# Attention scores of two heads side by side in 64-row halves of the TensorE array

### Which function is being tuned?

```python
x = x * s1[:, None, :]
x = (x - mu) * rsqrt(var + 1e-5)
q = heads(einsum('bsh,oh->bso', x, q_weight) * q_dc[:, None, :])     # 16 heads of 16
k = heads(einsum('bsh,oh->bso', x, k_weight) * k_dc[:, None, :])
v_flat = einsum('bsh,oh->bso', x, v_weight) * v_dc[:, None, :] * s2[:, None, :]
attn = softmax(einsum('bhqd,bhkd->bhqk', q, k) * 16 ** -0.5)
out = einsum('bhqk,bhkd->bhqd', attn, heads(v_flat))
y = einsum('bsh,oh->bso', out, w_weight) * w_dc + einsum('bsh,oh->bso', v_flat, u_weight) * u_dc
# logits = y @ Wr; top 2 of 8 experts, capacity 2560 each
h = silu(einsum('ecd,edf->ecf', xe, W1)) * einsum('ecd,edf->ecf', xe, W3)
ye = einsum('ecf,efd->ecd', h, W2)
out = x + scatter_add(tokens, weights * ye)
```

### Which lines change?

Queries and keys are kept in two fp32r parts instead of three bf16 parts, so a head's stack has three part products of 16 rows (48 rows) and two rows for the maximum, and is loaded into one 64-row half of the partitions; the other half holds a second head. Scores and shifted scores of two heads are issued as matmuls on the two halves, into two PSUM banks held as one tile; there is one such tile for scores and one for shifted scores, where there were two of one bank. VectorE takes the maxima of two heads, and ScalarE their exponentials, in one instruction. The slot is a loop over 8 pairs plus a lag of 2, with the other work put to new turns. GpSimd's steps that made the second and third part, and VectorE's that made the third part of the maxima, are gone. The maxima rows take four transfers instead of three, a half of the stacks eight instead of nine, and the copy of x to the output is made from SBUF instead of DRAM.

```diff
-KS = HD * 6
-KM = KS + 3
-LAG = 4
+KS = HD * 3
+KM = KS + 2
+ROW_TILE = P // 2
+PAIRS_QK = H // 2
+HALF = PAIRS_QK // C
+Q_ROWS = ((0, 2, 0), (2, 1, 0))
+K_ROWS = ((0, 1, 0), (1, 2, 0))
+STACK_LOADS = 2 * (len(Q_ROWS) + len(K_ROWS))
+LAG = 2
...
-        qst = [sb_attention(f"qst{p}", [P, H, S], BF16) for p in (0, 1)]
+        qst = [sb_attention(f"qst{p}", [P, PAIRS_QK, S], F32R) for p in (0, 1)]
...
-        sc_ps = banks[2:4]
-        st_ps = banks[4:6]
+        sc_ps = ctx.enter_context(nc.psum_tensor("scores", [P, 2, 512], F32))
+        st_ps = ctx.enter_context(nc.psum_tensor("shifted", [P, 2, 512], F32))
...
-            def scores(t, p, h):
...
-                pe.wait_ge(s_drained, (t * H + (h - 1)).value)
-                for c in range(C):
-                    ins = pe.matmul(sc_ps[h % 2][:, c * S:(c + 1) * S], qst[p][0:KS, h, c * P:(c + 1) * P],
-                                    kst[p][0:KS, h, :], start=True, stop=True)
+            def scores(t, p, g):
...
+                pe.wait_ge(s_drained, (t * PAIRS_QK + g).value)
+                for c in range(C):
+                    for a in (0, 1):
+                        rows = slice(a * ROW_TILE, a * ROW_TILE + KS)
+                        ins = pe.matmul(sc_ps[:, a, c * S:(c + 1) * S], qst[p][rows, g, c * P:(c + 1) * P],
+                                        kst[p][rows, g, :], start=True, stop=True)
...
-                pe.wait_ge(p_ready, (t * H + (h - 1 if h >= 2 else 0)).value)
-                for c in range(C):
-                    ins = pe.matmul(st_ps[h % 2][:, c * S:(c + 1) * S], kst[p][:, h, c * P:(c + 1) * P],
-                                    qst[p][:, h, :], start=True, stop=True)
+                pe.wait_ge(p_ready, (t * PAIRS_QK + g).value)
+                for c in range(C):
+                    for a in (0, 1):
+                        rows = slice(a * ROW_TILE, a * ROW_TILE + KM)
+                        ins = pe.matmul(st_ps[:, a, c * S:(c + 1) * S], kst[p][rows, g, c * P:(c + 1) * P],
+                                        qst[p][rows, g, :], start=True, stop=True)
...
-                dve.tensor_reduce(mx[:, :, h], sc_ps[h % 2][:, :].rearrange("p (c k) -> p c k", c=C), AX.X, ALU.max)\
+                dve.tensor_reduce(mx[:, :, :, g].rearrange("p c a -> p a c"),
+                                  sc_ps[:, :, :].rearrange("p a (c k) -> p a c k", c=C), AX.X, ALU.max)\
...
-                act.activation(probs[h % 8][:, :, :], st_ps[h % 2][:, :].rearrange("p (c q) -> p c q", c=C),
-                               ACT.Exp).then_inc(p_ready, 1)
+                act.activation(probs_pair[g % 4][:, :, :, :].rearrange("p a c q -> p a (c q)"), st_ps[:, :, :], ACT.Exp)\
+                    .then_inc(p_ready, 1)
...
-            def minus_max_small(t, p):
-
-                dve.wait_ge(drained[BANK["maxT"]], uses("maxT", t).value)
-                dve.tensor_copy(nm[:, 1, :], nrest[:, :]).then_inc(n2_ready, 1)
-                dve.wait_ge(n2_ready, (t + 1).value)
-                dve.tensor_tensor(nm[:, 2, :], nrest[:, :], nm[:, 1, :], ALU.subtract).then_inc(n3_ready, 1)
...
             def slot(s, p):
-                for i in range(H + LAG):
...
+                for g in range(PAIRS_QK + LAG):
+                    if g < PAIRS_QK and has(s, 1):
+                        scores(s + 1, 1 - p, g)
+                    if g >= LAG and has(s, 0):
+                        shifted(s, p, g - LAG)
...
+                    if g in (4, 6, 8) and has(s, 0):
+                        values(s, p, (g - 4) // 2)
...
+                    if g == 4 and has(s, -1):
+                        d_w(s - 1, 1 - p)
+                    if g == 5 and has(s, -1):
+                        d_lg(s - 1, 1 - p)
+                        d_y(s - 1, 1 - p)
...
+                    if g == 8 and has(s, 1):
+                        max_t(s + 1, 1 - p)
```

More of the change, by code:

```diff
@@ L167, in adaln_moe @@
         xT_lo = sb_attention("xT_lo", [P, C, S], F32R)
[L168 to L171, removed]
+        qparts = sb_attention("qparts", [P, C, 2, S], F32R)
+        kparts = sb_attention("kparts", [P, C, 2, S], F32R)
         vT = [sb_attention(f"vT{p}", [P, C, S]) for p in (0, 1)]
         vaug = [sb_attention(f"vaug{p}", [P, C, H, VW]) for p in (0, 1)]
-        qst = [sb_attention(f"qst{p}", [P, H, S], BF16) for p in (0, 1)]
[L175 to L179, removed]
+        qst = [sb_attention(f"qst{p}", [P, PAIRS_QK, S], F32R) for p in (0, 1)]
+        kst = [sb_attention(f"kst{p}", [P, PAIRS_QK, S], F32R) for p in (0, 1)]
+        mx = sb_attention("mx", [P, C, 2, PAIRS_QK])
+        nm = sb_attention("nm", [H, 2, S], F32R)
+        probs_pair = [sb_attention(f"probs{n}", [P, 2, C, S]) for n in range(4)]
+        probs = [probs_pair[n // 2][:, n % 2, :, :] for n in range(8)]
         wload = probs
@@ L227, in adaln_moe @@
         ye = sb("ye", [P, JT, D])
-        banks = [pb(f"bank{n}") for n in range(8)]
-        gen = banks[0:2]
-        sc_ps = banks[2:4]
-        st_ps = banks[4:6]
-        o_ps = banks[6:8]
+        gen = [pb(f"bank{n}") for n in (0, 1)]
+        sc_ps = ctx.enter_context(nc.psum_tensor("scores", [P, 2, 512], F32))
+        st_ps = ctx.enter_context(nc.psum_tensor("shifted", [P, 2, 512], F32))
+        o_ps = [pb(f"bank{n}") for n in (6, 7)]
+        banks = gen + [sc_ps[:, n, :] for n in (0, 1)] + [st_ps[:, n, :] for n in (0, 1)] + o_ps
         gen3 = [g[:, :].rearrange("p (c n) -> p c n", c=C) for g in gen]
@@ L384, in store_parts @@
             def store_parts(t, p):
[L386 to L389, removed]
+                for n, (use, parts) in enumerate((("q", qparts), ("k", kparts))):
+                    met = ahead(sp, uses(use, t))
+                    sp.wait_ge(const_ready, CONSTANTS)
+                    sp.wait_ge(drained[BANK[use]], met)
+                    sp.dma_start(parts_rows[n, p].rearrange("c n m s -> m c n s"), parts[:, :, :, :].bitcast(F32))\
                         .then_inc(parts_out[n], 16)
@@ L397, in load_stack @@
                 sp.wait_ge(parts_out[1], (t * 16 + 16).value)
[L399 to L407, removed]
+                sp.wait_ge(t_filled, ((t - 2) * PAIRS_QK + HALF * (half + 1)).value)
+                for n, st, runs in ((0, qst, Q_ROWS), (1, kst, K_ROWS)):
+                    for a in (0, 1):
+                        for row, count, part in runs:
+                            src = parts_rows[n, p, half, part:part + count]\
+                                .rearrange("n (d a g) s -> a (n d) (g s)", a=2, g=HALF)[a]
+                            at_row = a * ROW_TILE + row * HD
+                            sp.dma_start(st[p][at_row:at_row + count * HD, half * HALF:(half + 1) * HALF, :].bitcast(F32)
+                                         .rearrange("r g s -> r (g s)"), src).then_inc(stack_in[half][p], 16)
             def max_rows(t, p):
-                met = ahead(sp, t + 1)
+                met = ahead(sp, uses("maxT", t))
                 sp.wait_ge(const_ready, CONSTANTS)
[L412 to L415, removed]
+                sp.wait_ge(drained[BANK["maxT"]], met)
+                sp.wait_ge(t_filled, ((t - 1) * PAIRS_QK).value)
+                for a in (0, 1):
+                    for n in (0, 1):
+                        row = a * ROW_TILE + KS + n
+                        sp.dma_start(qst[p][row:row + 1, :, :].bitcast(F32),
+                                     nm[a * PAIRS_QK:(a + 1) * PAIRS_QK, n, :].bitcast(F32)).then_inc(nm_in, 16)
             def store_y(t, p):
@@ L431, in load_expert, with copy_x @@
                     .then_inc(w_raw_in, 16)
+            def copy_x(t, p):
+                met = ahead(sp, t * 16 + (32 - 16 * p))
+                sp.wait_ge(const_ready, CONSTANTS)
+                sp.wait_ge(x_in[p], met)
+                sp.dma_start(out[bass.ds(t.value, 1), :, :].rearrange("b (c p) d -> p (b c) d", p=P), x_tok[p][:, :, :])\
+                    .then_inc(out_is_x, 16)
             def pro():
@@ L435, in pro @@
                 load_x(Count(1), 1)
+                copy_x(Count(0), 0)
+                copy_x(Count(1), 1)
+                sp.wait_ge(rows_ready, 4)
                 store_parts(Count(0), 0)
@@ L528, in inverse_root @@
                 pool.tensor_tensor(rstd[:, :], var[:, :], minus_half[:, 0:C], ALU.pow).then_inc(rstd_ready, 1)
[L530 to L541, removed]
             def enter(t, p):
@@ L796, in _ @@
             for p in (0, 1):
-                dve.memset(kst[p][KS:P, :, :], 0.0).then_inc(rows_zero, 1)
+                for a in (0, 1):
+                    half_tile = a * ROW_TILE + ROW_TILE // 2
+                    dve.memset(kst[p][half_tile:half_tile + ROW_TILE // 2, :, :].bitcast(F32), 1.0)\
+                        .then_inc(rows_ready, 1)
             dve.wait_ge(const_ready, CONSTANTS)
@@ L813, in _ @@
                     if n in (WQ, WK):
-                        dst = wT[n][:, c, :].rearrange("p (k d h) -> p k h d", k=C, d=HD)
```

(129 more changed lines are left out.)

122 lines of the change are left out of this document (44 added, 78 removed).

### What did one profiled run look like?

One profiled execution on the slowest core, in us unless ns is written; L12 is line 12 of the kernel. 1 busy time (PEld: TensorE's weight loads), 2 busy tenths in 40 slices (PEclk: granted clock), 3 DMA queues, 4 the chain that ended last, 5 costly groups with the idle time before them and its releaser, 6 DMA issues.

```text
span 2327.8 us, 43007 instructions
## 1 busy us (share of the span) xinstructions
PE 2184.6 (94%) x14976; PEld 1807.3 (78%) x14976; DVE 1247.3 (54%) x3029; ACT 975.2 (42%) x1882; POOL 765.7 (33%) x706
## 2 busy tenths in 40 slices
PE   4799999999999983999999999999999999999997
PEld 4566777677777762888888888888888888888886
DVE  6777878888888872344344344343443433443342
ACT  1355555655655652333333333333333333333331
POOL 4233333333333322232322322332333333233232
PEclk9899999999999996999999999999999999999998
DMA  2466676677666653113113122112112112121110
GB/s 68 128 122 133 125 132 134 126 126 134 132 129 134 134 134 76 23 30 78 27 28 80 33 28 73 28 27 74 28 26 71 28 26 71 28 28 20 28 27 9
DMA packets 148416, 168.07 MB, mean 72 GB/s; under 512 B 30194, under 2 KB 127228, under 8 KB 147776
## 3 DMA queue, kind: packets, MB, share of 16 engines
q1 hardware_dynamic: 112144, 132.25, 26.8%
q0 software_dynamic: 36144, 34.09, 9.5%
HBM read 118.99 MB, written 63.21 MB: 78 GB/s over the span
## 4 chain that ended last, share of the span: by engine, by line
PE 73%; DMA 8%; DVE 5%; issue 5%; SPq 4%; POOL 2%; ACT 2%; DVEq 0%; POOLq 0%; ACTq 0%
PE bank L1231 18%; PE bank L1233 18%; PE bank L1232 18%; PE bank L1238 5%; PE bank L1299 4%; DMA kst<-parts_rows 4%; PE bank L1270 3%; PE bank L1287 2%; SPq L406 2%; PE bank L1408 2%; DVE mx L902 2%; POOL out_x L594 1%; SPq L415 1%; DMA out_x<-ye,tab 1%; PE bank L1226 1%
## 5 line engine op out<-in xcount | busy, mean ns | idle before, releaser
L1164 DVE TENSOR_TENSOR hid<-sg,bank 128x512 f32<-128x512 f32 x320 | 220.2, 688 | 757.4 <-ACT sg L767 757.4
L1231 PE MATMUL bank<-xeT_hi,w_lo 128*128 128x512 f32 x1280 | 500.4, 391 | 4.7 <-issue 3.3
L1233 PE MATMUL bank<-xeT_hi,w_hi 128*128 128x512 f32 x1280 | 502.0, 392 | 0.0
L1232 PE MATMUL bank<-xeT_lo,w_hi 128*128 128x512 f32 x1280 | 501.7, 392 | 0.0
L594 POOL DMA_INDIRECT out_x<-ye,tab x160 | 252.1, 1576 | 719.4 <-ACT ye L780 615.3
L767 ACT ACTIVATE sg<-bank 128x512 f32<-128x512 f32 x320 | 191.5, 598 | 551.2 <-PE bank L1233 551.2
L670 ACT ACTIVATE probs<-bank 128x512 f32<-128x512 f32 x512 | 297.9, 604 | 223.0 <-PE bank L1287 220.7
L902 DVE TENSOR_REDUCE mx<-bank 128x2 f32<-128x512 f32 x512 | 343.5, 688 | 65.3 <-PE bank L1270 50.3
L1231 PE MATMUL bank<-w_hi,hid_lo 128*128 128x256 f32 x1280 | 362.7, 283 | 0.2 <-DVE hid_lo L1154 0.2
L1232 PE MATMUL bank<-w_lo,hid_hi 128*128 128x256 f32 x1280 | 359.2, 281 | 0.0
L1233 PE MATMUL bank<-w_hi,hid_hi 128*128 128x256 f32 x1280 | 359.2, 281 | 0.0
(11 more groups left out here) (158 smaller groups left out, 2928.7 us busy)
## 6 DMA issues: line engine op xcount, KB each, us to landing
kst<-parts_rows SPq DMA_DIRECT2D x384, 64.0 KB, 2.6
w_raw<-in_L_ffn_W SPq DMA_DIRECT2D x24, 1024.0 KB, 7.2
parts_rows<-qparts SPq DMA_DIRECT2D x32, 384.0 KB, 4.7
parts_rows<-kparts SPq DMA_DIRECT2D x32, 384.0 KB, 3.9
qst<-parts_rows SPq DMA_DIRECT2D x64, 192.0 KB, 3.0
x_tok<-in_x SPq DMA_DIRECT2D x32, 256.0 KB, 7.4
qst<-parts_rows SPq DMA_DIRECT2D x64, 128.0 KB, 3.1
out_x<-in_x SPq DMA_DIRECT2D x32, 256.0 KB, 7.6
```

The costliest lines, as they stand in the source:

```text
L1164: dve.tensor_tensor(hid[f % 2][:, :], sg[f % 2][:, :], banks[4 + f % 2][:, :], ALU.mult)\
L1231: pe.matmul(dst, st_lo, mv_hi, start=start, stop=False)
L1232: pe.matmul(dst, st_hi, mv_lo, start=False, stop=False)
L1233: return pe.matmul(dst, st_hi, mv_hi, start=False, stop=stop)
```

### How long did it take before?

| | before |
|---|---|
| median of 3 runs (lowest to highest) | 2333.29 us (2331.46 to 2333.44) |
| span of the profiled execution | 2327.8 us |
| TensorE matmul busy | 2184.6 us, 94% |
| VectorE busy | 1247.3 us, 54% |
| ScalarE busy | 975.2 us, 42% |
| GpSimd busy | 765.7 us, 33% |
| DMA | 168.07 MB, mean 72 GB/s |

### What did the forecast say?

Two nearly equal bounds were seen on a 25.4 us batch: TensorE's back-to-back work and the stack-load loop. First stretch unchanged, second 0.7 us longer: +22 us over 32 batches, less 5 at the start, gives 2350 us, range 2275 to 2415.

### Did it help?

Slower: a run takes 3.8% more time than it did.

| | before | after |
|---|---|---|
| median (lowest to highest) | 2332.38 us (2326.04 to 2333.44, 4 runs) | 2419.93 us (2406.55 to 2426.34, 4 runs) |
| ratio, with its 95% interval | 1 | 1.0384 (1.0361 to 1.0407) |
| span of the profiled execution | 2327.8 us | 2404.9 us (its own time 2406.55) |
| start of the first and the last exponential of the attention | 83.4 and 886.0 us | 87.0 and 968.3 us |
| first up-projection of the experts to the end | 1392.2 us | 1389.7 us |

The change made the kernel 3.8% slower, and all of it is in the attention loop: from the first to the last exponential it takes 881.3 us instead of 802.6, 78.7 us more, while the span grows by 77.1 us. Every engine is busy for less time than before.

What follows compares the result with a forecast made beforehand.

Steps and rivals of the forecast that it cites:

- the second grows about 0.7 us net: Attention batch, from the scores behind the stack loads to the next transpose: 0.7 us longer, additions less savings.
- 0.6 us before the logits: Second stretch of a batch: TensorE was to wait 0.6 us ahead of the logits for longer pair instructions.
- 0.7 us before the seventh shifted pair: Second stretch of a batch: TensorE was to wait 0.7 us ahead of the seventh shifted pair.
- the third values group: Attention batch: this group of values matmuls moves ahead of the transpose of the maxima, 1.0 us.
- the matmul gain: Scores and shifted scores: half their matmul time goes if the halves run at once, 3.5 us a batch at most.
- sixteen more changes of tiling: TensorE in a batch: if a change of tiling makes the next scores take 0.32 instead of 0.22 us, about 1.6 us.
- the first stretch stays with the transfer: Attention batch, from the transpose of the maxima to the scores behind the stack loads: length unchanged, set by the transfer.
- a shorter start: Start of the kernel: 5 us less, set against the 22 us added by 32 batches.
- the loop it had drawn: Attention batch: transpose, VectorE steps, sync queue issuing maxima rows and stacks, 5.95 us transfer, TensorE until next transpose; about 25.3 us.

### Why was the prediction wrong?

The prediction was 2350 us, in a range from 2275 to 2415; measured were 2419.93. Slower was right, but the loss is 3.8% where 0.7% was forecast.

**The main cause.** From the first to the last exponential TensorE stands idle for 124.3 us instead of 43.2, while its matmuls are busy for 757.0 us instead of 759.4; the loop takes 78.7 us longer. TensorE waits because the loop of half as many turns puts steps that depend on one another into the same turn or the next, and one score tile and one shifted tile leave nothing to bridge a late step. The run that shows it moved the dependent steps one turn apart and kept the single tiles: the loss fell from 3.84% to 1.00%. In the order of the change, remedies for the tiles bring much less: 2.9% are left with maxima over half the keys, 3.1% with each head's bank released by itself. That the second buffer matters in an order made for it is shown too: in the kernel before, only making TensorE wait until both heads of a pair are emptied cost 4.1%. That this equals the loss of the change is chance, as the time is lost at another place: there the part of a batch ahead of the scores behind the stack loads grew by 2.0 us, in the change the part from those scores on by 1.7. With one buffer, whatever holds up VectorE or ScalarE reaches TensorE at the next pair; with the halved turns, much holds them up.

**The step that failed** is "the second grows about 0.7 us net". The prediction cut a batch in two: a first stretch, from the transpose of the maxima to the scores behind the stack loads, which was to keep its length, and a second, from those scores to the next transpose, which was to grow. In the batches whose granted clock stayed at 1.00 the first did keep its length (13.67 us before and after), and the second grew by 1.73 us (11.68 to 13.41). Its additions were sized well: 0.6 us before the logits and 0.7 us before the seventh shifted pair were 0.50 and 0.77 us in the batch at 500 us (484.48 to 509.82 us of the trace before, 496.87 to 523.72 after), and the third values group did move ahead of the transpose with its 1.0 us. The term that was mis-sized is the matmul gain set against them. The prediction does not give its size for this stretch, but to come from 2.3 to 0.7 us net it must be about 1.6 us. In the batch at 500 us, where the stretch before was shorter than on average, it grew by 2.12 us (11.32 to 13.44): of 2.27 us added the matmuls took back 0.15. The 1.0 us a batch between 1.73 and 0.7 is 33 us over 32 batches; about 24 us more came with the clock, and 9 us with the start (both below).

**Why the matmul gain was small.** The prediction credited the halves with 3.5 us a batch, less 1.6 us for sixteen more changes of tiling at 0.10 us. Over the whole batch at 500 us, at a granted clock of 1.00, TensorE is busy for 23.51 us where it was 24.09: 0.6 us less, not 1.9. The Trainium skill, page TensorEngine Tiling (Array Packing), section Tiling Modes, says that different tiles work in parallel and that changing the tiling mode drains TensorE. The trace agrees on the first: the matmuls of two halves start 0.003 us apart, and four shifted matmuls take 0.23 us. It is in line with the second: the same number of score matmuls, right behind the transposes of y, takes 0.44 us. That is 0.2 us more, as much as the prediction had for entering and leaving the halves together. But about half of it lies inside the group: the second two score matmuls start 0.219 us after the first two, in shifted scores 0.119. So something else, such as the loading of weights, may have a part, and no run separates it from the change of tiling. Beyond that, the output and skip projections now stand behind the values and take 1.94 us in the chain instead of 1.73. In sum a turn with values and a projection takes 3.59 us where its two turns took 3.70 or 3.71.

**A term put at nothing: the clock.** Nine of the 31 batches after had a stretch at 1.2 GHz instead of 2.4, before two; together they took 27 us more than at 2.4 GHz throughout, before 3 us. About 24 of the 78.7 us therefore lie in batches with a slow stretch. Some of that is waiting behind it: the longest of these batches, 34.8 us, also waits 3.7 us for a stack load. Why the clock falls is open. In the kernel before with the waits of single-buffered pairs TensorE stood idle as long, 125.1 us, and only two batches were slowed. The profiled execution had a mean granted clock of 0.969; the three others took 2419 to 2426 us at 0.962 to 0.964.

**Right by luck: the first stretch.** It kept its length, but not as "the first stretch stays with the transfer" has it. In the batch at 500 us the scores that end it were released by the maxima and not by a load. TensorE waits 0.74, 0.30 and 0.39 us for maxima there, and 0.63 us for the bank of the maxima's transpose, 2.1 us that the sum lacked. One maximum started 1.4 us late behind the low part of q, which itself waited for ScalarE. Without such waits the stretch would have become shorter: with maxima over half the keys it took 12.85 us, with the dependent steps one turn apart 12.98. The prediction walked along TensorE's program and asked only there what each step needs; it did not walk along VectorE's queue with one score tile in mind.

**The start.** The prediction took 5 us off for a shorter start; the first exponential came 3.7 us later.

**Where its picture held.** With the dependent steps one turn apart, the chain is the loop it had drawn: transpose, maxima rows, stack loads, a transfer of 5.62 us, 25.94 us in a batch near 500 us of its trace. That the time is 1.0100 of the kernel before, near the 1.007 forecast, does not confirm the sum and is luck: the waits it counted are gone there (for the logits' input 1.1 us instead of 15.1 over the loop, and none before the seventh shifted pair of that batch), and the first stretch is shorter.

**What stays open.** With the dependent steps one turn apart, neither shorter maxima (1.0120) nor release by head (1.0115) gains anything. With the shorter maxima, waits for maxima fall from 24.0 to 2.6 us and those for the stack loads rise from 21.3 to 35.7 us, and the loop keeps its length within 0.6%. The chain puts the last per cent on the load loop, but no run made the loads earlier, so how it divides between loads, array and clock is not settled. A second pair tile was not tried: the kernel holds eight PSUM banks, two each for the general tiles, scores, shifted scores and values, and it would have taken two more for each of the two tiles. Nor was the kernel before run with two buffers and the halved turns, so the order's cost without the single tiles is not measured.

### What carries over to other kernels?

Before two tiles become one wide tile, follow the queue of the engine that empties it: every late input ahead of the emptying instruction becomes a wait of the producer, even if both engines are far from busy all the time. A loop with half as many turns needs its offsets looked at again, step by step; here that was worth 2.8%. Do not credit a packed matmul with half its time before the work around it is timed too: here eight short ones a turn, between other shapes, gained a tenth of a microsecond a turn. And when one edit alone costs as much as the whole change, look whether it costs it at the same place; here it did not.

### What did the runs show of the hardware?

Two heads in 64-row halves do overlap in fp32r: their matmuls start 0.003 us apart, and four matmuls of 256 columns take 0.23 us, against 0.22 us for two of bf16 over 96 rows. Work behind a 64-row pair can get longer: the transposes of v show 0.66 us in the timeline right behind the shifted scores in halves, 0.60 behind those on the full array. An instruction over 1024 elements took less than two over 512: a maximum 1.221 us against twice 0.688, an exponential 1.024 us against twice 0.605. The same 220 matmuls of a batch were busy for 25.08 us with a stretch at 1.2 GHz in it, for 23.73 us in the next batch at 2.4 GHz throughout. Some three waits a batch of 0.9 us (99 of them, 86.9 us in all) cost a kernel with none of the change's instructions 4.1%: 2414.16 us, with only the waits of single-buffered pairs added.
